# Refined attention: products that nothing reads, issued where TensorE waits for a new tile's scores and for the last batch's probabilities

### What does this kernel compute?

```python
scores = jnp.einsum('bhid,bhjd->bhij', q, k) * scale
kerple = -p * jnp.log1p(a * dist[None])
combined = jnp.concatenate([attn_t, kerple_t], axis=-1)      # 32 values for each (i, j)
hdn = jax.nn.gelu(jnp.dot(combined, w1) + b1, approximate=False)
refined = jnp.transpose(jnp.dot(hdn, w2) + b2, (0, 3, 1, 2))
scores = scores + kerple[None] + refined
scores = jnp.where(causal[None, None], scores, -jnp.inf)
weights = jax.nn.softmax(scores, axis=-1)
out = jnp.einsum('bhij,bhjd->bhid', weights, v)
```

### What does the change do?

A helper issues products of `kron1` and 512 columns of a table into a PSUM bank that the next product overwrites. Four are put ahead of the wait for the scores at the first `hidden` of each tile, and two ahead of the wait for the probabilities at the first `transpose` of each tile's last batch. In `transpose` the waits for the probabilities and the padding come after those for the PSUM bank.

```diff
         @block.tensor
         def _(pe):
+            def warm(to, count):
+
+                for _ in range(count):
+                    nc.tensor.matmul(to, kron1[0:64, :], hid_tab[0:64, 0:BANK], start=True, stop=True)
+
             def scores(m, j):
...
                 if place[m] >= 2:
                     pe.wait_ge(hp_read, 2 * (place[m] - 1))
+                if n == of_tile[k][0]:
+                    warm(hp(m, 0), 4)
                 if n == 0 or needs[n] > max(needs[:n]):
...
             def transpose(t):
                 _, k, g, c0 = turns[t]
-                pe.wait_ge(p_normed, NG * k + g + 1)
-                pe.wait_ge(padded, sum(x <= (k, g) for x in zeroed))
                 if t >= 3:
                     pe.wait_ge(z_out, t - 2)
                 if k and t < turns_before[k] + 3:
                     pe.wait_ge(oT_out, 2 * k)
                     pe.wait_ge(x_step, k)
+                if c0 == 0 and g == NG - sizes[k][-1]:
+                    warm(z(t), 2)
+                pe.wait_ge(p_normed, NG * k + g + 1)
+                pe.wait_ge(padded, sum(x <= (k, g) for x in zeroed))
                 for c in range(c0, min(c0 + 4, length[k] // P)):
```

### What did one profiled run look like?

The page is one execution under the profiler, slowest core; times in us unless marked ns, Lnnn a source line. Parts: engine busy times, 40 slices in busy tenths (PEclk is TensorE's granted clock), DMA queues, the critical chain, the costliest instruction groups (busy, mean ns, idle before and its releaser), DMA issues. The chain is left out here.

```text
span 2799.6 us, 34092 instructions
## 1 busy us (share of the span) xinstructions
PE 2355.8 (84%) x11509; PEld 1128.8 (40%) x11509; DVE 1768.8 (63%) x3372; ACT 1282.0 (46%) x1998; POOL 534.7 (19%) x719
## 2 busy tenths in 40 slices
PE   5999989999656578988888797889888797884998
PEld 3433344333445333444433434424443534343433
DVE  5676766767522557756657373667657474665898
ACT  3654546545222336654636254436647355361221
POOL 0000000000044333322223041523324031230000
PEclk9999999999778789999998898989999898997999
DMA  3000000000222232212130221232121221302343
GB/s 97 1 1 1 1 1 0 1 1 1 70 80 55 75 91 79 61 38 66 41 94 19 57 61 27 73 85 67 37 72 50 57 72 31 87 1 63 87 94 76
DMA packets 134670, 137.70 MB, mean 49 GB/s; under 512 B 28592, under 2 KB 106064, under 8 KB 132304
## 3 DMA queue, kind: packets, MB, share of 16 engines
q1 hardware_dynamic: 132464, 131.48, 17.6%
q0 software_dynamic: 2048, 4.20, 0.5%
HBM read 47.30 MB, written 17.04 MB: 23 GB/s over the span
## 5 line engine op out<-in xcount | busy, mean ns | idle before, releaser
L1497 ACT ACTIVATE work<-work 128x1024 f32<-128x1024 f32 (+24 forms) x304 | 281.2, 932 | 510.1 <-DVE work L1582 508.9
L1582 DVE TENSOR_TENSOR work<-ps,hid_tab 128x512 f32<-128x512 f32 (+30 forms) x768 | 352.6, 510 | 203.2 <-PE ps L1428 200.9
L1542 POOL TENSOR_TENSOR arena<-arena,score_tab 128x512 f32<-128x512 f32 (+27 forms) x384 | 360.9, 942 | 586.1 <-PE ps L1428 586.1
L1428 PE MATMUL ps<-arena,kron 64*128 64x512 f32 (+24 forms) x1216 | 319.6, 606 | 116.4 <-DMA arena<-xT 74.7
L564 ACT ACTIVATE ca_p<-ca_s,exp_shift 128x1024 f32<-128x1024 f32 x256 | 271.4, 1110 | 251.5 <-PE ca_s L507 251.5
L1438 PE MATMUL ps<-work,kron 128*64 128x512 f32 (+24 forms) x1216 | 306.4, 582 | 41.9 <-DVE mx L1592 30.7
L1414 PE MATMUL ps<-kT,qs 128*128 128x512 f32 (+7 forms) x768 | 302.3, 521 | 9.2 <-DVE stage L1562 5.4
L576 DVE TENSOR_TENSOR ca_acc<-ca_acc,ca_p 128x1024 f32<-128x1024 f32 x192 | 233.1, 1214 | 72.3 <-ACT ca_p L564 65.5
L507 PE MATMUL ca_s<-qT,kT 64*128 64x512 f32 x1024 | 259.4, 626 | 3.6 <-PEq L66 3.6
L518 PE MATMUL ca_o<-ca_p,V 128*64 128x512 f32 x1024 | 247.5, 605 | 0.0
L1453 PE MATMUL ps<-ident,arena 128*128 128x128 f32 x1152 | 205.7, 305 | 35.1 <-ACT arena L1509 20.9
(11 more groups left out here) (255 smaller groups left out, 3002.3 us busy)
## 6 DMA issues: line engine op xcount, KB each, us to landing
arena<-stage SPq DMA_DIRECT2D x80, 256.0 KB, 3.5
arena<-xT SPq DMA_DIRECT2D x80, 256.0 KB, 3.5
wb<-expert_weights SPq DMA_DIRECT2D x32, 512.0 KB, 6.3
queries<-arena SPq DMA_DIRECT2D x16, 512.0 KB, 3.5
stage<-queries SPq DMA_DIRECT2D x14, 512.0 KB, 4.3
arena<-stage SPq DMA_DIRECT2D x16, 224.0 KB, 3.1
arena<-xT SPq DMA_DIRECT2D x16, 224.0 KB, 3.2
arena<-stage SPq DMA_DIRECT2D x16, 192.0 KB, 2.9
```

The source lines that it names most:

```text
L1428: last = nc.tensor.matmul(hp(m, a)[:, 0:groups * w].rearrange("p (g w) -> p g w", g=groups), kron1[half, :], F(n)[half, :, :], start=True, ...
L1497: nc.scalar.activation(h2, h2, ACT.Gelu).then_inc(gelu_made, 1)
L1542: last = nc.gpsimd.tensor_tensor(f, f, score_tab[:, start:start + w], op=ALU.add)
L1582: last = nc.vector.tensor_tensor(hs(n)[:, a * BANK + i * w:a * BANK + i * w + w], hp(m, a)[:, i * w:i * w + w], hid_tab[:, start:start + w ...
```

### What were the times without the change?

| what | value |
|---|---|
| median of 3 runs | 2797.3 us (2793.45 to 2797.37) |
| the profiled execution: time, span | 2801.53 us, 2799.6 us |
| TensorE matmuls busy (PE) | 2355.8 us, 84% of the span |
| VectorE busy (DVE) | 1768.8 us, 63% |
| ScalarE busy (ACT) | 1282.0 us, 46% |
| mean granted clock of TensorE | 0.919 of full speed |
| first and last start of a hidden product | 1031.1 us, 2488.2 us |

### Faster or slower?

Change in run time: +1.4%.

The changed kernel takes 2836.23 us (median of 4 runs, 2827.44 to 2841.46); the kernel before takes 2795.38 us beside it. The ratio is 1.0137 with a 95% interval of 1.0115 to 1.016: 40.9 us slower, where 2787 us was forecast.

A forecast was written before the change was run, and what follows sets the result against it. Where the change acts, TensorE was taken to pace the start of a tile and ScalarE the end. The sum was 2797.3 - 18 + 8, about 2787 us, with a range of 2768 to 2806.

The forecast's parts named there:

- a gain at the tile starts, 18 us: First hidden product of a tile: holding the clock gains at most 14 x 2 = 28 us, of which about two thirds counted.
- its first step: At a tile's first hidden product TensorE waits for the scores' DMA: 14 waits, 74.7 us, 5.3 us each.
- The next step: At tile starts, four products leave 1.5 to 2.7 us of an average wait idle; the clock survives that most times.
- the price: Half clock after the wait costs hidden products and scores 1.7 us per tile start, some 2 us with the transposes.
- a loss of 0.5 us each, 8 us: At each of 16 tiles' last batch, two products delay transposes; faster transposes count against it, though ScalarE's copies limit them.
- the reading of a wait of 5.4 us: Before one tile's last transposes, a 5.37 us wait was put down to ScalarE's copies that free the transpose buffers.
- the price of the products: Products of 512 columns: four take 3.8 us at a tile start, two 1.9 us at the last batch, double at half clock.
- four fit into the waits that were there: At tile starts, four products of 3.8 us fit an average wait of 5.3 us.
- The path it named for a slower kernel: Remaining idle drops the clock, tile starts gain nothing, tails lose 1 us in 16 tiles: 2813 us; slower by over 0.2%: 0.20.

### Why was the prediction wrong?

The main cause of the slowdown is where the products stand. 8 of the 16 tile starts and all 16 tails (the place ahead of the first transpose of a tile's last batch) lay in stretches in which TensorE was not waiting for what the products were to bridge, so most of their time was added to the path of TensorE, the busiest engine. With the products at those 8 tile starts alone the kernel was 19.3 us slower, with those at the tails alone 28.3 us slower, and with those at the 8 tile starts that did wait 3.3 us faster. The three sum to 44.3 us; the whole change measured 40.9 us, within the intervals.

The forecast of a gain at the tile starts, 18 us, went wrong at its first step. It took the 14 waits for the scores' DMA, 74.7 us in all, for 14 of the 16 tile starts. Only 8 of them were; by lining up the two traces these make 50.0 us (7.2 + 5.3 + 6.4 + 5.7 + 7.8 + 5.4 + 6.2 + 6.0). The other six come in the middle of a tile, where the second block of columns of a long tile lands. At the 8 starts without a wait the four products put the work behind the hidden products off by 2.9 to 3.4 us each, 26.4 us in all, a loss to which the forecast gave no term: 19.3 us measured, so some was taken up later. A row of waits tells how often a line waited, not at which of its instructions.

The next step, that the clock would survive the rest of the wait at most places, failed too. What was seen of the price was right: the tile start that it read spent 2.08 us on hidden products that take 1.13 us at full clock. But the products ended about 2 us before the scores landed. With the products only where TensorE waited, the first hidden products started at full clock at 2 of 8 places, and there the half clock came about a microsecond later instead; at one of them the scores behind took 2.34 us against 1.97 us in the kernel before. The half-clock stretches of this attention shrank by 10.1 us in all (231.6 to 221.5 us in one profiled run each), and the gain was 3.3 us. In the full change the first hidden products started at full clock at 4 of 8 places, and at two of these, with 1.65 and 1.75 us of the wait left, no half clock followed; with the products only where TensorE waited it came at the same two places, with 1.66 and 1.74 us left. So the length of what is left does not decide it alone, and what does stays open. Whether products that last to the end of the wait would hold the clock was not tried.

For the tails the forecast was a loss of 0.5 us each, 8 us, because ScalarE's copies out of PSUM would limit them. They measured 28.3 us, 1.8 us each, against the 1.9 us that two products take at full clock (at six of the 16 places they ran wholly or partly at half clock). The step that failed is the reading of a wait of 5.4 us, put down to ScalarE, as one that stood ahead of the last batch. It stood in the middle of the batch before, where ScalarE worked through the exponentials of the next tile ahead of its copies: with the change the same wait was still there (5.33 us), 14 transposes followed, and the products came after them. The transposes' two long waits for probabilities (3.4 us) stood at the third batch of the longest tile, the long ones for copies (3.3 and 5.4 us) inside a batch, none at the first transpose of a last batch; at 14 of the 16 places TensorE came there without idling, and at the other two it had idled 1.8 us for a wait that the change leaves ahead of the products. That ScalarE was not the limit is shown by its own idle time: it waited 80.3 us for transposes before, 116.9 us with two products at each tail, and 155.8 us with four, when the kernel lost 62.2 us.

What the forecast had right was the price of the products, 3.8 us for four and 1.9 us for two (3.70 and 1.98 us in the trace), and that four fit into the waits that were there (with products only in these, 0.9 to 3.0 us of each wait were left). The path it named for a slower kernel, no clock gained and 1 us lost at each tail, was the right kind, but it counted no loss at the tile starts and little over half of the loss at the tails.

### What carries over to other kernels?

Before work is put into an engine's waits, find each wait at its own instruction in the timeline: a line's total says nothing of which occurrences waited, and a place that the schedule calls a wait may have none. Filler at a place without a wait cost most of its duration here, on the engine that sets the pace (19.3 us for 26.4 us by which it put later work off); filler of the same length where the wait exists cost nothing. Filler that is to hold a clock is worth measuring with the whole wait covered, since what it leaves open may bring the slow stretch anyway.

### What was not expected of the hardware?

The half clock can come after the work has resumed. With the four products only at the tile starts that had a wait, at one start 2.08 us of idling were left behind them; the hidden products ran in 1.13 us, as at full clock, and only the scores behind them were slowed, to 2.34 us from the 1.24 us that they take at full clock. The Trainium skill, on the page "TensorE: Matmul & The Clock Gate" (Part 1, "What's actually happening"), has the clock set by how busy TensorE has been recently; this trace agrees, in that a stretch at half clock followed the idling although work was already running.

Adding 81 us of work to TensorE did not lower its mean granted clock: 0.922 to 0.930 in the four runs with all the products, 0.919 to 0.926 in 13 runs of the kernel before.
